# Low halves of the expert weights made on GpSimd in two passes instead of on VectorE in one

## What was changed

GpSimd scales each of the 36 chunks in its staging buffer by 256 (`chunk_scaled`), ScalarE then makes the high half without a scale, and GpSimd subtracts the high half from the scaled chunk (`chunk_lo`). A new semaphore `w_sc` counts the scaled chunks. VectorE's passes over the expert weights are gone; those over the attention weights (`Wa`) stay. The GpSimd queue holds the loads of the first 20 chunks, the scalings and subtractions, and the row gathers, in the order below. The last four chunks are made after the first two gathers.

```diff
--- before.py
+++ after.py
@@ -198,6 +198,7 @@
 
         consts_up, small_in, b2_in, bsum_done = sem("consts_up"), sem("small_in"), sem("b2_in"), sem("bsum_done")
         w_in, wo_in, w_hi, w_lo = sem2("weight_loaded"), sem2("opening_weight_loaded"), sem("weight_hi_done"), sem("weight_lo_done")
+        w_sc = sem("weight_scaled")
         wr_hi, wr_lo = sem("router_weight_hi"), sem("router_weight_lo")
         x_in, xo_in, rows_st, base_st = sem2("x_loaded"), sem2("x_again_loaded"), sem2("rows_stored"), sem2("base_stored")
         stats_d, aggr_d, var_d, sd_d = sem("bn_stats_done"), sem("mean_var_step"), sem("var_done"), sem("std_done")
@@ -423,17 +424,40 @@
             count(iota_c, [[1, COLS]])
             count(tok, [[SEQ, NB], [1, TB], [0, 2]], base=-(ROWS // 2), by_partition=TB).then_inc(consts_up, 1)
 
-            with pool.Fori(0, CH_OPEN // 2) as g:
-                for q in range(2):
-                    pool.wait_ge(w_lo, g * 2 + q + 1)
-                    pool.dma_start(stage[:, q, :],
-                                   wts[ds(g * 2 + q, 1)].rearrange("a p n -> (a p) n")).then_inc(w_in[q], 16)
+            def chunk_scaled(c):
+                if c < CH_OPEN:
+                    pool.wait_ge(w_in[c % 2], (c // 2 + 2) * 16)
+                else:
+                    pool.wait_ge(wo_in[c % 2], ((c - CH_OPEN) // 2 + 1) * 16)
+                pool.tensor_scalar(stage[:, c % 2, :], stage[:, c % 2, :], S_W, None, ALU.mult).then_inc(w_sc, 1)
+
+            def chunk_lo(c):
+                pool.wait_ge(w_hi, c + 3)
+                pool.tensor_tensor(Wt[:, c, 1, :], stage[:, c % 2, :], Wt[:, c, 0, :], ALU.subtract).then_inc(w_lo, 1)
+
+            for c in range(2):
+                pool.wait_ge(w_lo, c + 1)
+                pool.dma_start(stage[:, c, :], wts[c]).then_inc(w_in[c], 16)
+            chunk_scaled(0)
+            for c in range(2, CH_OPEN):
+                chunk_scaled(c - 1)
+                chunk_lo(c - 2)
+                pool.wait_ge(w_lo, c + 1)
+                pool.dma_start(stage[:, c % 2, :], wts[c]).then_inc(w_in[c % 2], 16)
+            chunk_lo(CH_OPEN - 2)
+            chunk_scaled(CH_OPEN - 1)
+            chunk_lo(CH_OPEN - 1)
 
             pool.wait_ge(n_d, NB * 4 + 4)
             pool.dma_start(b2b[:, :, :].rearrange("p e c -> p (e c)"),
                            b2.to_broadcast([P, (E + 1) * C])).then_inc(b2_in, 16)
             pool.dma_start(bob, bo.to_broadcast([P, C])).then_inc(b2_in, 16)
 
+            for c in range(CH_OPEN, NCH - 4):
+                if c == NCH - 8:
+                    pool.wait_ge(route_d, 1)
+                chunk_scaled(c)
+                chunk_lo(c)
             pool.wait_ge(list_d, 1)
 
             def gather(g, q):
@@ -447,7 +471,12 @@
                     pool.indirect_dma_start(
                         out=xg[:, q, h, :], out_offset=None, in_=rows_d[:, :],
                         in_offset=bass.IndirectOffsetOnAxis(ap=idxc[:, q, h:h + 1], axis=0)).then_inc(xg_in[q], 16)
-            with pool.Fori(0, NT // 2) as g:
+            for q in range(2):
+                gather(0, q)
+            for c in range(NCH - 4, NCH):
+                chunk_scaled(c)
+                chunk_lo(c)
+            with pool.Fori(1, NT // 2) as g:
                 for q in range(2):
                     gather(g, q)
             gather(NT // 2, 0)
@@ -475,10 +504,15 @@
         def _(act):
             A = nc.scalar.activation
 
-            def split_hi(q, turn, dst, loaded=w_in):
-
-                act.wait_ge(loaded[q], turn * 16 + 16)
+            def split_hi(q, turn, dst):
+
+                act.wait_ge(w_in[q], turn * 16 + 16)
                 A(dst, stage[:, q, :], ACT.Copy, scale=S_W).then_inc(w_hi, 1)
+
+            def chunk_hi(c, i):
+
+                act.wait_ge(w_sc, c + 1)
+                A(chunk_of(c, 0), stage[:, i % 2, :], ACT.Copy).then_inc(w_hi, 1)
 
             def std(b, q):
                 act.wait_ge(var_d, b + 1)
@@ -532,7 +566,7 @@
                 A(xt[:, q, :, :].rearrange("p s n -> p (s n)"), bank16(T_B), ACT.Copy).then_inc(xt_d, 1)
 
             def chunk(b, i):
-                split_hi(i % 2, b + (1 + i // 2), chunk_of(b * 2 + i, 0))
+                chunk_hi(b * 2 + i, i)
 
             def batch(b, q, g):
                 kvT_hi(b)
@@ -619,7 +653,7 @@
 
             def opening_chunks(J):
                 for i in range(2):
-                    split_hi(i, J, chunk_of(J * 2 + (CH_OPEN + i), 0), wo_in)
+                    chunk_hi(J * 2 + (CH_OPEN + i), i)
 
             act.wait_ge(n_d, NB * 4 + 4)
             silus(0, 0, 0)
@@ -679,10 +713,6 @@
                 V.scalar_tensor_tensor(out=lo, in0=stage[:, q, :], scalar=S_W, in1=hi,
                                        op0=ALU.mult, op1=ALU.subtract).then_inc(w_lo, 1)
 
-            def chunk(b, i):
-                c = b * 2 + i
-                split_lo(c + 2, i % 2, chunk_of(c, 0), chunk_of(c, 1))
-
             def stats(b, q, turn):
                 dve.wait_ge(x_in[q], turn * 16 + 16)
                 for t in range(TB):
@@ -787,10 +817,8 @@
                 kv_part(b + 1, 2)
                 attend(b, q, g, (0, 1))
                 kv_part(b + 1, 3)
-                chunk(b, 0)
                 attend(b, q, g, (2, 3))
                 q_part(b + 1, 0)
-                chunk(b, 1)
                 q_part(b + 1, 1)
 
             stats(0, 0, 0)
@@ -825,20 +853,14 @@
             logits(b + 1)
             kv_part(b + 1, 2)
             attend(b, 0, b // 2, (0, 1))
-            chunk(b, 0)
             kv_part(b + 1, 3)
             attend(b, 0, b // 2, (2, 3))
-            chunk(b, 1)
             for h in range(2):
                 q_part(b + 1, h)
-            chunk(b, 2)
             b = NB - 1
             kvT_lo(b)
-            chunk(b, 1)
             kvo_lo(b)
             attend(b, 1, b // 2)
-            chunk(b, 2)
-            chunk(b, 3)
 
 
             def over_e(small):
@@ -940,11 +962,6 @@
                                        scalar=1.0 / (S_H * S_W), in1=addend,
                                        op0=ALU.mult, op1=ALU.add).then_inc(y_ev, 1)
 
-            def chunks(J):
-                for i in range(2):
-                    c = J * 2 + (CH_OPEN + i)
-                    split_lo(c + 2, i, chunk_of(c, 0), chunk_of(c, 1))
-
             def shared_out(J, q, turn):
 
                 dve.wait_ge(bs_in[q], turn * 16 + 16)
@@ -955,7 +972,6 @@
                 J = g * 2 + q
                 h_parts(J + 1, 1 - q)
                 columns_equal(m)
-                chunks(J)
                 columns_rows(m)
                 if last:
                     partitions_equal(m)
@@ -964,18 +980,14 @@
                     partitions_equal(m)
 
             h_parts(0, 0)
-            for i in (4, 5):
-                chunk(b, i)
             choices()
             h_parts(1, 1)
             gates()
             shared_out(0, 0, 0)
-            chunks(0)
             h_parts(2, 0)
             dve.wait_ge(rank_d, 1)
             V.tensor_copy(ranks.rearrange("p g e -> p (g e)"), bank[R_B][:, 0:(NG + 1) * E]).then_inc(rank_read, 1)
             dve.wait_ge(rank_read, 1)
-            chunks(1)
             places()
             dve.wait_ge(route_d, 1)
             shared_out(1, 1, 0)
@@ -985,9 +997,7 @@
             opening(2, 1, 3, last=True)
             dve.wait_ge(tab_ps, 5)
             V.tensor_scalar_add(list_i[:, :], bank[R_B][:, 0:COLS], float(ROWS // 2)).then_inc(list_d, 1)
-            chunks(N1 - 2)
             h_parts(N1 - 1, 1)
-            chunks(N1 - 1)
             shared_out(N1 - 2, 0, N1 // 2 - 1)
             shared_out(N1 - 1, 1, N1 // 2 - 1)
             dve.wait_ge(b2_in, 32)
```

## The computation

```python
def reference(x, ...):                     # x: (8, 512, 256) f32
    xn = (x - mean) / sqrt(var + 1e-5)
    q, k, v = split(xn @ W_qkv.T); q = relu(q) + EPS; k = relu(k) + EPS
    kv = k^T v;  z = 1 / (q . k.sum + EPS)
    attn = (q kv z) @ W_out.T + b_out
    logits = relu(xn @ Wr1 + br1) @ Wr2 + br2
    top 2 of 8 experts per row, weights w = softmax(top gates / 2)
    ffn = silu(xn @ Ws1 + bs1) @ Ws2 + bs2
    for e in range(8):
        ffn += w[e] * (silu(xn @ We1[e] + be1[e]) @ We2[e] + be2[e])
    return x + attn + ffn
```

## Baseline

| | |
|---|---|
| median of 3 runs | 808.07 us (807.95 to 808.36) |
| profiled execution, span | 806.5 us |
| TensorE matmul busy | 759.0 us (94%) |
| VectorE busy | 410.5 us (51%) |
| ScalarE busy | 459.7 us (57%) |
| GpSimd busy | 188.2 us (23%) |

### Profiler output for the unedited kernel

How to read it: one execution, slowest core, us unless ns; L and a number is a source line. 1 busy time by engine, 2 the same in 40 slices (tenths; PEclk the granted TensorE clock), 3 DMA queues, 4 the chain that set the end, 5 groups by cost and what they waited for, 6 DMA issues and landing times.

```text
span 806.5 us, 20964 instructions
## 1 busy us (share of the span) xinstructions
PE 759.0 (94%) x6869; PEld 640.4 (79%) x6870; DVE 410.5 (51%) x829; ACT 459.7 (57%) x938; POOL 188.2 (23%) x239
## 2 busy tenths in 40 slices
PE   4999999999897999999999999999999999999862
PEld 3666666678786898999998999999899998888751
DVE  6788888668997422332322333332233332366564
ACT  4667677667764655556655556655555665444420
POOL 3000000010002322222212222212222210077774
PEclk9999999999999999999999999999999999999986
DMA  7366645665555211111111111111111121256654
GB/s 254 117 207 204 190 159 176 199 219 163 180 168 165 77 53 52 52 39 46 46 52 52 52 39 52 41 50 52 52 51 40 44 47 41 86 178 205 182 180 124
DMA packets 39839, 88.37 MB, mean 110 GB/s; under 512 B 5664, under 2 KB 13984, under 8 KB 39680
## 3 DMA queue, kind: packets, MB, share of 16 engines
q1 hardware_dynamic: 29632, 56.48, 20.6%
q0 software_dynamic: 10176, 31.47, 13.5%
HBM read 58.83 MB, written 29.10 MB: 109 GB/s over the span
## 4 chain that ended last, share of the span: by engine, by line
PE 72%; POOL 8%; DVE 7%; issue 6%; DMA 4%; ACT 1%; POOLq 0%; SPq 0%; DVEq 0%; ACTq 0%
PE bank L1195 27%; PE bank L1218 27%; PE bank L1100 5%; POOL expert_rows L465 4%; POOL b_rows L465 3%; PE bank L1136 3%; PE bank L1110 2%; PE bank L1184 2%; PE bank L1091 2%; DMA weight_stage<-in_wts 2%; DVE expert_weights L679 2%; PE bank L1079 1%; PE bank L1122 1%; PE bank L1071 1%; PE bank L1085 1%
## 5 line engine op out<-in xcount | busy, mean ns | idle before, releaser
L606 ACT ACTIVATE hidden<-bank,b_columns 128x256 f32<-128x256 f32 x440 | 184.2, 473 | 227.4 <-PE bank L1195 212.5
L1218 PE MATMUL bank<-expert_weights,hidden_parts 128*128 (+1 forms) x2640 | 299.5, 274 | 7.2 <-DVE hidden_parts L930 7.2
L1195 PE MATMUL bank<-tile_rows_T,expert_weights 128*128 128x256 f16 x2640 | 300.2, 274 | 4.1 <-DMA tile_rows_T<-rows_T_scratch 4.0
L1195 PEld LDWEIGHTS bank<-tile_rows_T,expert_weights 128*128 (+1 forms) x2640 | 259.1, 98 | 36.5 <-issue 4.5
L1218 PEld LDWEIGHTS bank<-expert_weights,hidden_parts 128*128 128x128 f16 x2640 | 257.7, 98 | 37.9 <-DVE hidden_parts L930 7.8
L930 DVE SCALAR_TENSOR_TENSOR hidden_parts<-hidden,hidden_parts 128x512 f16<-128x512 f32 x220 | 145.4, 690 | 185.1 <-ACT hidden_parts L611 185.1
L611 ACT ACTIVATE hidden_parts<-hidden 128x512 f16<-128x512 f32 x220 | 132.7, 631 | 0.0
L447 POOL DMA_INDIRECT tile_rows<-rows_scratch,gather_rows x78 | 87.5, 1122 | 43.2 <-POOL gather_rows L442 31.3
L442 POOL COPY gather_rows<-list_rows 128x2 int32 (+1 forms) x39 | 13.7, 353 | 336.3 <-PE bank L1184 256.9
L938 DVE SCALAR_TENSOR_TENSOR y_rows<-bank,b_rows 128x512 f32<-128x512 f32 x39 | 27.0, 692 | 118.7 <-PE bank L1218 118.7
L481 ACT ACTIVATE expert_weights<-weight_stage 128x1024 f32 (+1 forms) x38 | 39.9, 1059 | 25.0 <-DMA weight_stage<-in_wts 14.5
(11 more groups left out here) (133 smaller groups left out, 504.8 us busy)
## 6 DMA issues: line engine op xcount, KB each, us to landing
weight_stage<-in_wts POOLq DMA_DIRECT2D x20, 512.0 KB, 3.8
expert_out_scratch<-y_rows SPq DMA_DIRECT2D x39, 256.0 KB, 2.0
expert_weights<-in_x SPq DMA_DIRECT2D x16, 512.0 KB, 4.9
weight_stage<-in_wts SPq DMA_DIRECT2D x16, 512.0 KB, 4.3
rows_scratch<-normed_parts SPq DMA_DIRECT2D x8, 512.0 KB, 2.9
rows_T_scratch<-normed_T SPq DMA_DIRECT2D x8, 512.0 KB, 5.9
base_scratch<-expert_weights SPq DMA_DIRECT2D x8, 512.0 KB, 4.2
tile_rows_T<-rows_T_scratch SPq DMA_DIRECT2D x16, 256.0 KB, 4.3
```

Source lines behind the costliest of these rows:

```text
L606: ins = A(hb[:, k, i * TILE:(i + 1) * TILE], bank[UP_B[k]][:, i * TILE:(i + 1) * TILE], ACT.Silu, bias=b1s[:, ds(eb + (2 * k + i), 1)], sc ...
L1195: ins = mm(bank[UP_B[k]][:, i * TILE:(i + 1) * TILE], Wt[:, ds(e4 + c, 1), a, col:col + P].rearrange("p a n -> p (a n)"), xt[:, q, 2 * m + ...
L1218: ins = mm(bank[Y_B[q]][:, h * C:(h + 1) * C], hs[:, q, a, i, h * P:(h + 1) * P], Wt[:, ds(e4 + (2 + i // 4), 1), m, i % 4 * C:(i % 4 + 1) ...
```

## Timing with the edit

The kernel now needs 8.6% more time.

The changed kernel took 876.62 us (median of 4, 875.75 to 880.18) against 808.01 us before: a ratio of 1.0857, 95% interval 1.0835 to 1.088, so 68.6 us slower. The profiled execution's span is 874.9 us against 806.5 us.

The account below looks back on a forecast made before the run. TensorE's products set the pace until about 150 us and after 269 us, the weight chunks between; GpSimd's serial queue starts the expert products some 32 us late, the rest keeps pace, so 808 becomes about 840 us, range 822 to 866.

Parts of the forecast that it names:

- The price of the two passes: GpSimd's scale and subtract of one weight chunk: 2.4 to 4.6 us together by estimate, taken as 3.4 us.
- Nothing lost in the attention batches: Attention batches, two chunks in 18.5 us: 2 x 7.8 us of GpSimd queue fits, so nothing is lost.
- The chunks behind the attention: From 150 us: a chunk every 7.8 us, first silus 12 us late, the 20th chunk's high half 17 us late.
- The shared tiles and the list of rows: Shared tiles: ScalarE's waits add a few us, VectorE's relief returns about 5 us; list at about 274 instead of 253.75.
- The relief of VectorE: Before the list of rows: VectorE, spared 1.22 us a chunk, returns about 5 us.
- The last four chunks behind the gathers: After the list: gathers 6.5 us, then four serial chunks of about 5 us each; last low half at about 301.
- The rest keeps its pace: From the expert products on: they start some 32 us late and nothing more is lost behind.
- The strongest counter-case: GpSimd passes near 1.2 us and short landings hide the queue, VectorE's routing waits shrink: about 802 us; faster given 4%.

## Looking back

### Why the prediction was right in its direction and wrong in its size

The forecast was 840 us, range 822 to 866; the kernel took 876.6 us against 808.0 before: 68.6 us lost in place of 32. The main cause is the one that was forecast: GpSimd's one queue, in which each chunk's load, scale (2.77 us) and subtract (2.12 us) follow each other, and in the last 16 chunks a wait for ScalarE's high half between the two, becomes the slowest chain from the end of the attention (150 us) to the first routed tile. In the changed kernel 86% of the chain of waits from 150 to 335 us is that loop, and changing nothing but the order of loads and passes in GpSimd's queue gave about 20 us back (855.6 us). Three steps of the prediction failed. It priced GpSimd's two passes at 3.4 us a chunk, and they took 4.89. It counted the queue from a low half (the 13th chunk's) that ends at 152 us, and that one ended at 159.6. And it put at nothing that passes on GpSimd and operations on VectorE hold each other up. Of the 37 us that it missed, about 16 lie before the high half of chunk 19 (the 20th, counted from 0), 11 in the shared tiles, 7 between the list of rows and the first routed product, and 3 behind. In order:

1. **The price of the two passes.** The prediction put them at 3.4 us together, bounded by 2.4 and 4.6 from GpSimd's iota, which reads nothing, and VectorE's pass. Undisturbed they took 2.77 + 2.12 = 4.89 us, above the upper bound. The miss is the scale: with f32 in and out it took longer than the subtract with its two inputs. With the scale left out the kernel took 826.9 us, 49.7 us less. The Trainium skill ("GPSIMD Engine Reference", "4.1 Engine selection") calls one-input operations on GpSimd roughly line-rate and two-input ones about 2x slower than VectorE's; the subtract's 2.12 us against 1.22 for VectorE's pass is near that, the scale's 2.77 us isn't, and the measurement decides.

2. **Nothing lost in the attention batches.** Nearly right for TensorE: 2 x 9.1 us just fits into the 18.5 us of a batch. With the change TensorE ran the last q products of the attention at 157.2 us, against 154.3 before. But GpSimd's queue left the batches with nothing in hand, which the next step pays for.

3. **The chunks behind the attention.** Forecast were 7.8 us a chunk, the first silus 12 us late and the high half of chunk 19 17 us late (18 by the forecast's own times, 179 and 197). Measured: 9.1 us a chunk, 24.5 and 32.7 us. The 1.5 us of the passes' price explain the whole difference of 1.3 us a chunk. It made 6.4 us over the last five of these chunks. The other 9 us were there already at chunk 14, whose high half came at 166.5 us where the forecast's sum needs 157.6. The forecast counted from a low half that ends at 152 us, a time that stands in none of its rows; in the changed kernel that low half ended at 159.6 us. The queue had come to it at 9 to 10 us a chunk, and one load had taken 6.5 us in place of about 3.8. With only the first 20 chunks on GpSimd the kernel took 840.4 us, 32.3 us more than before.

4. **The shared tiles and the list of rows.** Forecast was a net loss of about 3 us here; measured were 14.0. The step left out that the two engines block each other. Most VectorE operations with two inputs that began under a GpSimd subtract ended only after it, and a GpSimd scale waited for a running one. The timeline of the changed kernel, 255 to 263 us:

```profile
255.38 2.12 POOL L436 TENSOR_TENSOR expert_weights<-weight_stage,expert_weights 128x1024 f16<-128x1024 f32 x1 [1.27 <-ACT expert_weights L515]
255.70 3.95 DVE L945 TENSOR_TENSOR expert_weights<-expert_weights 128x2048 f16<-128x2048 f16 x1
...
257.47 4.81 POOL L432 TENSOR_SCALAR weight_stage<-weight_stage 128x1024 f32<-128x1024 f32 x1
...
262.42 1.06 ACT L515 ACTIVATE expert_weights<-weight_stage 128x1024 f32 x1 [2.13 <-POOL weight_stage L432]
```

   The one-hot comparison (L945) took 2.28 us before and 3.95 here, across the subtract; the scale behind it took 4.81 us in place of 2.77. The last line shows ScalarE held by it. Over 36 chunks the scales took 108.1 us where 36 x 2.77 are 99.7, and the subtracts 78.3 where 36 x 2.12 are 76.3: 10 us more on the queue that sets the pace. About 9 of these 10 us lie between chunk 19 and the list, on the chain of waits itself, so by estimate they are the larger part of the 14.0. ScalarE's silus of successive shared tiles started 14.3 us apart (271.28 and 285.56 us), against 12.0 before (223.37 and 235.41 us). How much the blocking alone can do was measured apart: passes on GpSimd that nobody waits for cost the kernel before 32 us (840.4), and 22.9 us (802.3 to 825.3) a kernel whose VectorE no longer made the low halves of the last 16 chunks. With the last 16 chunks really made on GpSimd the list came at 270.8 us, and with passes that nobody waits for, beside a VectorE without these low halves, at 269.9. So in this stretch the passes' mere running suffices for about the same delay as the passes with all their waits; the runs don't split the 14 us further. The relief of VectorE that the prediction counted as 5 us is real (the kernel that left out both engines' passes over these chunks made its list at 246.8 us, 6.9 us earlier) and was used up.

5. **The last four chunks behind the gathers.** Forecast were 27 us from the list to the last low half. Measured were 34.1 us from the list (300.5) to the first routed product (334.6), 15.5 before: four times about 6.2 us in place of 5, the gathers 6.6 us as forecast, and 1.6 us in which GpSimd finished chunk 31 first. Again it is the passes' 1.5 us a chunk. With these four on VectorE that stretch was 19.8 us and the kernel took 862.7 us, 13.9 us less.

6. **The rest keeps its pace.** Nearly: 3.0 us were lost behind it, 1.7 of them in the first 96 products at a granted clock of 0.87, after TensorE had stood still for 14 us under the wait for the last silus.

The strongest counter-case, short passes that hide the queue, for 802 us, had no ground: only the kernel that left out the low halves of the last 16 chunks on both engines reached that (802.3 us).

### What to carry to other kernels

An engine that looks idle in the busy shares can take work only at the pace of its whole loop. Before moving it there, add up load, passes and handshakes of one piece as they stand in that engine's order, and compare with the pace of the stage behind, not with the stage where it fits; here 9.1 us a chunk fitted beside the attention and cost 32 us directly after it. An operation moved to GpSimd is priced by a row of the same kind and type, and its two-input passes are charged to VectorE as well.

### What the runs showed of the hardware

- GpSimd scaled 128 x 1024 f32 in place in 2.77 us and subtracted (f32 and f16 in, f16 out) in 2.12 us; VectorE's fused pass over the same chunk took 1.22 us.
- A VectorE operation with two inputs begun under GpSimd's subtract ended about 0.3 us after it: 2.35 us in place of 0.42. A longer one, the 128x2048 f16 comparison, ended 2.15 us after it, 3.95 us in place of 2.28. A one-input `TENSOR_SCALAR` on 128x64 int32 was held too, 2.12 us in place of 0.19. The reductions of 256 f32 kept their 0.42 us, and an operation with one of its two inputs in a `bank` kept its 0.68 us.
- A GpSimd scale that met a running VectorE one-hot comparison took 4.81 us in place of 2.77; already running, it stretched VectorE's two-input operations less than a subtract did (0.81 us in place of 0.43).
- Fifteen pairs of GpSimd passes without a single waiter made a kernel of 808 us 32 us slower.
